# Layer two of a graph-network kernel: two looped stages written as one unrolled stage

### Which function is being tuned?

```python
x = x + (attn_out @ W_o + b_o)                      # end of layer 1 (heads divided by their softmax sums)
h = relu(layernorm(x))                              # layer 2
mask = (adj > 0); deg = mask.sum(-1)
agg = einsum('ij,bjf->bif', mask, h) / max(deg, 1)
x = x + relu(h @ W_self + b_self + where(deg > 0, agg @ W_neigh + b_neigh, 0))
h = relu(layernorm(x)) @ W                          # layer 3 starts: features, and two scores for each node
```

### What does the change do?

`nodes2` does all of it and `neighbours` is empty. All loops over batches are unrolled. While TensorE sums batch b, W_o, norm, transposes and the W_neigh/W_self projection of batch b+1 are put between row tiles, and so are norm 3, transposes and features of batch b-1. g, own and x2 stay in SBUF in two buffers each, and their stores and loads are gone. The sums have two PSUM slots where there were four. The bias b_o comes in by one bf16 matmul for each 512 columns (three rows that add up to it) in place of a GpSimd addition. The reciprocals of batch 0 are spread by TensorE from the tile that holds all of them; for batches 1 to 7 they come spread by DMA. The last batch's tail goes in quarters, with DVE and ACT sharing its copies.

```diff
     def nodes2: buffers
-        g = s.sb("g", [P, T, 2, F], F16)
-        own = s.sb("own", [P, T, F])
+        g = [s.sb(f"g{k}", [P, T, 2, F], F16) for k in range(2)]
+        own = [s.sb(f"own{k}", [P, T, F]) for k in range(2)]
-        sum_ps = s.ps("sum_ps", [P, SLOTS, BANK])          # SLOTS = 4
+        sum_ps = s.ps("sum_ps", [P, 2, BANK])
+        y_ps = s.ps("y_ps", [P, BANK])
+        h_ps = s.ps("h_ps", [P, BANK])
     TensorE
-            def divide(b):
...
-                    nc.tensor.matmul(ry_ps[:, q % 2, :], sel[:].rearrange("k h d -> k (h d)"), rz[:, q * BANK:(q + 1) * BANK],
-                                     start=True, stop=True).then_inc(spread, 1)
+            def project(b, q):
+                pe.wait_ge(divided, CH * b + q + 1)
+                if not (first(b) and q == 0):
+                    pe.wait_ge(x2_done, CH * b + q)
+                nc.tensor.matmul(y_ps[:], ones[:], bo_rows[:].rearrange("p t f -> p (t f)"), start=True, stop=False, skip_group_check=True)
+                for t in range(4 * q, 4 * q + 4):
+                    mm = nc.tensor.matmul(y_ps[:, (t % 4) * P:(t % 4 + 1) * P], ot[:, t * P:(t + 1) * P], wo[:],
+                                          start=False, stop=True, skip_group_check=True)
+                mm.then_inc(y_done, 1)
+            def turn(b, k):
+                more, follows = not last(b), not first(b)
+                turns2 = {9: (0,), 10: (1,), 11: (2,), 12: (3,)}
+                pairs = {10: (0,), 11: (1,), 12: (2, 3), 13: (4, 5), 14: (6, 7)}
+                for it in range(T):
+                    neighbour_sum(b, k, it)
+                    if it < CH and more:
+                        project(b + 1, it)
+                    if it in (4, 5) and follows:
+                        turn3(b - 1, 2 * (it - 4))
+                        turn3(b - 1, 2 * (it - 4) + 1)
+                    if 6 <= it < 6 + TH and follows:
+                        features3(b - 1, it - 6)
+                    if more:
+                        if it == 12:
+                            features2(b + 1, 2)
+                            features2(b + 1, 3)
+                            turn2(b + 1, 3)
+                            continue
+                        for q in turns2.get(it, ()):
+                            turn2(b + 1, q)
+                        for r in pairs.get(it, ()):
+                            features2(b + 1, r)
     DVE
+            def turn(b, k, half):
...
+                for it in range(T):
+                    mean(b, k, half, it)
+                    if it == 1 and follows:
+                        shifts3(b - 1)
+                    if it < CH and more:
+                        add_x1(b + 1, 1 - k, it)
+                    if it == CH - 1 and more:
+                        stats2(b + 1)
+                    if it == 6:
+                        residual(b, k, 0)
+                    if it == 7 and more:
+                        shifts2(b + 1)
+                    if it == 8:
+                        residual(b, k, 1)
+                    if it == 9 and not (isinstance(b, int) and b >= B - 2):
+                        divide(b + 2)
...
+                        for r in lows.get(it, ()):
+                            low(b + 1, 1 - k, r)
+                    if it == 12:
+                        residual(b, k, 2)
+                residual(b, k, 3)
+                stats3(b)
     SyncE
-                sp.dma_start(rz[:], io["sums"][bass.ds(b, 1)].rearrange("one p n -> p (one n)")).then_inc(heads_loaded, 16)
+                for hd in range(HEADS):
+                    sp.dma_start(rz[hd * HD:(hd + 1) * HD, :],
+                                 io["sums"][bass.ds(b, 1), hd, :].partition_broadcast(HD)).then_inc(heads_loaded, 16)
     all engines
-            with pe.Fori(0, B - 1) as b:
+            for b in range(B):
+                turn(b, b % 2)
```

More of the change, by code:

```diff
@@ L1332, in nodes2 @@
 def nodes2(nc, io, keep):
-    GB = 4
+    E = F + 2
+    THREES = [range(t, min(t + 3, T)) for t in range(0, T, 3)]
+    TH = len(THREES)
+    PAIRS = T // 2
+    PARTS = HEADS + 1
+    CHAIN = NORM_STEPS + 1
     with ExitStack() as stack:
         s = Scope(nc, stack, "p2")
-        ot = s.sb("ot", [P, N])
         all_sums = s.sb("all_sums", [P, BANK])
-        rz = s.sb("rz", [HEADS, N])
-        sel = s.sb("sel", [HEADS, HEADS, HD])
+        ot, rz = s.sb("ot", [P, N]), s.sb("rz", [P, N])
@@ L1352, in nodes2 @@
+        hT3 = s.sb("hT3", [P, N])
+        h = s.sb("h", [P, T, F + 1])
+        dots = s.sb("dots", [P, T, 2])
         wo = s.sb("wo", [P, F])
         wns = s.sb("wns", [P, 2 * F])
+        w = s.sb("w", [P, E])
+        w_rows = s.sb("w_rows", [P, F])
+        a_cols = s.sb("a_cols", [P, 2])
         bo, bs, bn = s.sb("bo", [P, F]), s.sb("bs", [P, F]), s.sb("bn", [P, F])
+        bo_part = [s.sb(f"bo_part{k}", [P, F], BF16) for k in range(3)]
+        bo_left = s.sb("bo_left", [P, F])
+        bo_rows = s.sb("bo_rows", [P, 4, F], BF16)
@@ new lines, in nodes2, with rounds, first, last @@
+        tail_done, tail_kept = s.sem("tail_done"), [s.sem(f"tail_kept{k}") for k in range(2)]
+        h_done, h_kept, scores_kept, h_stored = s.sem("h_done"), s.sem("h_kept"), s.sem("scores_kept"), s.sem("h_stored")
+        block = s.block()
+        def rounds(eng, turn):
+            for b in range(B):
+                turn(b, b % 2)
+        def first(b):
+            return isinstance(b, int) and b == 0
+        def last(b):
+            return isinstance(b, int) and b == B - 1
+        def spread(q):
+            return sum_ps[:, q, :] if q < 2 else g_ps[:, q - 2].rearrange("p two f -> p (two f)")
@@ L1404, in _ @@
+            def turn(b, k):
+                if not (isinstance(b, int) and b >= B - 2):
+                    sp.wait_ge(y_done, CH * (b + 2))
+                    load_heads(b + 2)
+                    sp.wait_ge(x2_done, CH * (b + 2))
+                    load_x1(b + 2)
+                if not first(b):
+                    store_h(b - 1)
+                store_x3(b, k)
             across = io["sums"].rearrange("b h (c n) -> (b h c) n", n=BANK)
             sp.dma_start(all_sums[:], across).then_inc(sums_loaded, 16)
+            sp.dma_start(bo[:], io["L1_gnn_b_o"][0:1, :].partition_broadcast(P)).then_inc(bo_in, 16)
@@ L1416, in _ @@
[L1416 to L1421, removed]
+            sp.wait_ge(y_done, CH)
+            load_heads(1)
+            sp.wait_ge(x2_done, CH)
+            load_x1(1)
+            for b in range(B):
+                turn(b, b % 2)
+            for k in range(2):
+                sp.wait_ge(tail_kept[k], TH // 2)
+            sp.dma_start(io["h_nodes"][bass.ds(B - 1, 1)].rearrange("one p t f -> p (one t) f"), h[:]).then_inc(h_stored, 16)
@@ L1423, in _ @@
+            for k in range(2):
+                sp.wait_ge(x3_stored[k], 8 * B)
+            sp.wait_ge(h_stored, 16 * B)
         @block.gpsimd
         def _(pool):
-            nc.gpsimd.memset(minus_half[:], -0.5).then_inc(consts_ready, 1)
[L1426 to L1445, removed]
+            def root2(b):
+                if not first(b):
+                    pool.wait_ge(normed2, CH * b)
+                norm_root(nc, pool, tmp2, minus_half[:], rstd2[:], chain2, b * CHAIN + NORM_STEPS, rooted2)
+            def root3(b):
+                if not first(b):
+                    pool.wait_ge(normed3, b)
+                norm_root(nc, pool, tmp3, minus_half[:], rstd3[:], chain3, b * CHAIN + NORM_STEPS, rooted3)
@@ L1449, in divide @@
             def divide(b):
-                dve.wait_ge(heads_loaded, 32 * (b + 1))
+                dve.wait_ge(heads_loaded, 16 * (PARTS * b + 1))
                 for q in range(CH):
[L1452 to L1482, removed]
@@ new lines, in stats2, with shifts2, low @@
+            def stats2(b):
+                dve.wait_ge(chain2, b * CHAIN + 1)
+                norm_stats(nc, dve, st2, tmp2, chain2, b * CHAIN + 1)
+            def shifts2(b):
+                norm_shift(nc, dve, tmp2, rstd2[:], shift2[:], chain2, rooted2, b + 1)
+            def low(b, k, r):
+                pair = slice(2 * r, 2 * r + 2)
+                dve.wait_ge(hi_done, PAIRS * b + r + 1)
+                nc.vector.tensor_tensor(g[k][:, pair, 1, :], g_ps[:, r % 2, :, 0:F], g[k][:, pair, 0, :], ALU.subtract).then_inc(lo_done, 1)
+                nc.vector.tensor_tensor(own[k][:, pair, :], g_ps[:, r % 2, :, F:2 * F], bias[:, pair, :], ALU.add).then_inc(own_done, 1)
@@ new lines, in mean @@
+            def mean(b, k, half, it):
+                if it == 0 and not first(b):
+                    dve.wait_ge(x3_stored[k], 16 * half)
+                dve.wait_ge(summed, T * b + it + 1)
+                nc.vector.scalar_tensor_tensor(out=x3[k][:, it, :], in0=sum_ps[:, it % 2, 0:F], scalar=keep["rdeg"][:, it:it + 1],
+                                               in1=own[k][:, it, :], op0=ALU.mult, op1=ALU.add).then_inc(part_done, 1)
```

(190 more changed lines are left out.)

433 lines of the change are left out of this document (153 added, 280 removed).

### What does the profiler show before the change?

The page is one execution under the profiler, slowest core; times in us unless marked ns, Lnnn a source line. Parts: engine busy times, 40 slices in busy tenths (PEclk is TensorE's granted clock), DMA queues, the critical chain, the costliest instruction groups (busy, mean ns, idle before and its releaser), DMA issues. The chain is left out here.

```text
span 3910.8 us, 71249 instructions
## 1 busy us (share of the span) xinstructions
PE 3535.3 (90%) x21228; PEld 1849.5 (47%) x21228; DVE 3162.2 (81%) x7145; ACT 1732.2 (44%) x3560; POOL 1820.8 (47%) x854
## 2 busy tenths in 40 slices
PE   5669999666999999999999999999968799789999
PEld 4669999441111111111111111111116599689999
DVE  6768888658999989999898998989967555367777
ACT  7811111552656656566565665656625423311100
POOL 2300000113888878888888887888843101100000
PEclk8779999886999999999999999999977799899999
DMA  6422121462100110001101010100125534221211
GB/s 238 168 100 82 50 87 50 154 232 104 27 19 14 29 27 27 21 12 29 27 27 26 8 27 27 27 23 11 28 90 210 199 144 155 101 91 68 82 65 45
DMA packets 66868, 288.66 MB, mean 74 GB/s; under 512 B 12483, under 2 KB 14917, under 8 KB 47045
## 3 DMA queue, kind: packets, MB, share of 16 engines
q1 hardware_dynamic: 64228, 267.55, 19.5%
q0 software_dynamic: 2304, 16.84, 1.0%
HBM read 174.12 MB, written 110.23 MB: 73 GB/s over the span
## 5 line engine op out<-in xcount | busy, mean ns | idle before, releaser
L1327 POOL TENSOR_TENSOR a_w<-a_w,keep_mask_t 128x1024 f32<-128x1024 f32 x768 | 1635.7, 2155 | 407.2 <-ACT a_w L1314 407.1
L1263 DVE CUSTOM_DVE_ANT_0 a_mx_ps<-a_mx_ps,a_mbias 128x512 f32<-128x512 f32 x2112 | 1389.4, 719 | 142.1 <-PE a_mx_ps L1189 129.6
L1314 ACT ACTIVATE a_w<-a_sc_ps 128x512 f32<-128x512 f32 x2048 | 1111.4, 595 | 812.3 <-PE a_sc_ps L1231 810.9
L1205 PE MATMUL a_o_ps<-a_w,a_v 128*33 128x512 f32 x4096 | 1083.6, 609 | 5.7 <-POOL a_w L1327 5.7
L839 PE MATMUL g_acc<-g_hv,g_w 128*128 128x129 f32 x8192 | 924.5, 276 | 36.4 <-ACT g_hv L797 24.8
L839 PEld LDWEIGHTS g_acc<-g_hv,g_w 128*128 128x128 f32 x8192 | 923.1, 193 | 38.1 <-DVE g_w L776 38.1
L776 DVE SCALAR_TENSOR_TENSOR g_w<-g_row,keep_s,keep_mask_t 128x1024 f32<-128x1024 f32 x512 | 647.2, 1282 | 203.7 <-PE g_acc L839 184.4
L1231 PE MATMUL a_sc_ps<-a_qs,a_ks 97*128 97x512 f16 x2048 | 634.4, 392 | 0.0
L1189 PEld LDWEIGHTS a_mx_ps<-a_ks,a_qs 32*128 32x128 f16 x2112 | 94.8, 91 | 893.9 <-DVE a_mx L1263 469.3
L1189 PE MATMUL a_mx_ps<-a_ks,a_qs 32*128 32x512 f16 x2112 | 411.3, 396 | 77.5 <-DVE a_mx L1263 33.4
L1276 DVE TENSOR_TENSOR a_w<-a_w,keep_mask_t 128x1024 f32<-128x1024 f32 x256 | 460.2, 1798 | 0.7
(11 more groups left out here) (178 smaller groups left out, 2278.2 us busy)
## 6 DMA issues: line engine op xcount, KB each, us to landing
p_x<-x SPq DMA_DIRECT2D x24, 1024.0 KB, 8.3
g_h<-h_nodes SPq DMA_DIRECT2D x16, 1032.0 KB, 6.2
p_adj_in<-in_adj SPq DMA_DIRECT2D x16, 1024.0 KB, 7.8
g_row<-u_rows SPq DMA_DIRECT2D x32, 512.0 KB, 7.3
a_v<-v SPq DMA_DIRECT2D x18, 528.0 KB, 3.6
a_ks<-k_hi SPq DMA_DIRECT2D x72, 128.0 KB, 2.8
a_qs<-q_hi SPq DMA_DIRECT2D x72, 128.0 KB, 3.0
v<-p_v SPq DMA_DIRECT2D x8, 1056.0 KB, 6.8
```

The costliest lines, as they stand in the source:

```text
L1205: mm = nc.tensor.matmul(o_ps[2 * HD * a:2 * HD * a + HD + 1, c % 2, :], v[u][:, jt, a, :], w[:, g % PB, a, :], start=(jt == 0), stop=(jt = ...
L1263: last = nc.vector.tensor_tensor_reduce(out=mx_ps[:, buf, a, :], in0=mx_ps[:, buf, a, :], in1=mbias[:, t, kc * BANK:(kc + 1) * BANK], scal ...
L1314: nc.scalar.activation(w[:, g % PB, a], sc_ps[:, n % SB], ACT.Exp, scale=SCALE).then_inc(exp_done, 1)
L1327: nc.gpsimd.tensor_tensor(w[:, g % PB], w[:, g % PB], keep["mask_t"][:, jt, c * BANK:(c + 1) * BANK].unsqueeze(1).to_broadcast([P, 2, BANK ...
```

### What were the times without the change?

| what | us |
|---|---|
| median of 3 runs (lowest, highest) | 3907.07 (3902.5, 3911.31) |
| profiled execution: its own time, its span | 3912.55, 3910.8 |
| mean granted TensorE clock of the span | 0.939 |
| `nodes2`, read from the trace | 2880 to 3122 |
| `neighbours` up to the last matmul of its sums | 3122 to about 3389 |
| its tail, then layer 3's first instruction | 3389 to 3419.7 |
| last batch's features start, and end | 3406.3, 3412.4 |

### Faster or slower?

Run time went down by 2.5%.

The changed kernel took 3810.71 us (median of 4 runs, 3807.11 to 3814.44), the kernel before 3907.97 us beside it: a ratio of 0.9753, 95% interval 0.9736 to 0.9769, 97 us faster. The profiled execution has a span of 3808.4 us, against 3910.8.

A forecast was written before the change was run, and what follows sets the result against it. The first stage was taken as bound by hand-overs between TensorE, VectorE and DMA, the second by TensorE alone. Opening 68, slow start 3, work 363, stalls 12, tail 25 make 471 us against 540: 3838 us, range 3815 to 3868.

The forecast's parts named there:

- the one forecast: First stage: its TensorE work moves into the second stage's stream, which was full and at clock 1.00.
- the tail: After the last batch's sums: done in quarters, put at 25 us instead of 31.
- the opening: Reciprocals and batch 0 up to its low halves, mostly at the low clock: put at 68 us.
- TensorE sets the pace of the merged stage: Merged sums: priced by TensorE's work at full clock, 363 us, with 12 us allowed for stalls.
- the forecast's way to a slower kernel: Merged stage: stalls at every tile, clock near 0.81, 375 us become about 463; some 3940 us; slower given 0.03.
- the sum: Both stages and tail: 68 + 3 + 363 + 12 + 25 = 471 us against 540.
- TensorE's work in 8 batches: Merged stage at full clock: sums 224, layer 3's work 43, next batch's work 96; 363 us.
- stalls, and a slow start of the sums: Merged sums: 12 us for VectorE's lag and norm 3, 3 us for a slow first few microseconds.

### Why the direction was right and the gain was put 28 us too low

The main cause of the 97 us is the one forecast: the first stage's work went between the row tiles of the sums. In the kernel before, the stage of the mask's sums kept TensorE full at clock 1.00. In the stage ahead of it TensorE was idle for 74 of 242 us, at a mean clock of 0.74. From TensorE's first matmul to its last that stage took 203 us for 8 batches; in the changed kernel the same work takes 43 us for batch 0 and, between row tiles, 13.1 us for each of the others, 135 in all. These 68 us are the largest part of the 99 that the traces differ by when the 4 us that layer 1 ended earlier are left out. With all else left as changed but the next batch's work put behind the 16 row tiles, the kernel took 3969.2 us, 158 us more than the changed kernel and 62 more than the one before. That order is stricter than the old one, 33 us between two batches' sums where the old first stage took 23.8 us a batch; even at 23.8 it would come to about 3905 us, an estimate. So without the interleaving, merging, unrolling and staying in SBUF gain next to nothing here. Unrolling alone left the old kernel at 3906.46 us against 3907.3.

In a batch of the old first stage TensorE was busy 20.3 of 23.8 us, at a mean clock of 0.78. By starts at clock 1.00 its work would take 15.7 us, 3.5 of them the spread of the reciprocals. So of the nearly 11 us that each batch saves, some 3.5 are the spread, now done by DMA, some 3.4 are waits and some 4.6 the lower clock, less 0.9 us for the bias: an estimate.

The rest of the gain lies outside the interleaving. TensorE's first matmul comes 14.9 us after layer 1's last instead of 29.7, because batch 0's heads are no longer loaded behind the trip of the reciprocals to DRAM and their spread starts from the tile at hand. The 14.0 us between the two stages are gone; 10.3 of them were a wait for a weight's load and 3.0 a wait for g. And the tail is 7.0 us shorter. The forecast had these three only inside its terms for the opening and the tail.

"TensorE sets the pace of the merged stage" was right. With one projection issued twice the sums grew by 47 us for 112 matmuls of 0.43 us; with 26.4 us more for VectorE the time stayed at 3811.15 us. The clock was 0.99 over the merged stage, so the forecast's way to a slower kernel (stalls at every tile and a clock near 0.81) did not come about.

The step that failed is the sum: 471 us for opening, sums and tail, where the trace has 441. Its largest mis-sized term is the opening, put at 68 us and measured at 55.9. All four terms were put too high, so nothing cancelled:

| term | forecast | measured |
|---|---|---|
| opening, from 2880 to the first row tile | 68 | 55.9 (51.9, and 4.0 us because the stage began earlier) |
| TensorE's work in 8 batches | 363 | about 353 |
| stalls, and a slow start of the sums | 12 + 3 | 8 |
| tail | 25 | 24.0 (3292.9 to 3316.9) |

- The opening. The forecast gave 68 us as one figure without parts, on the ground that the clock is mostly low. The clock was indeed mostly low, 0.65 on average, and is not the main reason for the miss. It was 0.84 while W_o began, and the first two W_o quarters took 1.05 us each; with the spread replaced by a DMA trip it was 0.50 there, each quarter took 1.91 us, and W_o as a whole took 1.6 us longer. What the trace has in place of the 68 us, from layer 1's last matmul on, is 14.9 us until the reciprocals are ready, 5.4 us of spread, and 37.6 us from the first W_o matmul to the first row tile (57.9 together, as 2880 lies 2 us behind that matmul in the kernel before). Which of these the forecast had too long stays open, since it prices none of them. The spread by TensorE is worth some 9 us in batch 0: with the DMA trip the first row tile comes 10.4 us later and the kernel takes 9.4 us more.
- TensorE's work. The forecast took prices from the busy time of groups at the end of a stretch: 1.50 us for 6 tiles of features, 1.04 for 8 transposes. Start to start they cost 1.34 (twice 0.67) and 0.88, since the last matmul's end is overlapped by the next group. By starts a full turn costs 27.9 (sums, 16 of 1.745) + 4.4 (W_o with bias, 4 of 1.11) + 1.8 (transposes, 4 of 0.44) + 6.9 (projection, 4 of 1.73) + 5.3 (layer 3: 2 of 0.88, 5 of 0.67 and 0.23), 46.4 us before rounding, instead of 47.8; eight batches make 8 x 27.9 + 7 x 18.5 = 353.
- The stalls. The forecast gave 12 us to VectorE's lag behind two sum slots and to a norm that comes just in time for row tile 4, and 3 us to a slow start. It took VectorE to be busy some 40 us of a full turn; it was busy 32.9 us (3021.44 to 3067.80). The sums waited for it 0.5 us in all, and they started at clock 1.00, 1.0 us after the projection of batch 0. The norm was the stall that did come, but only in the last turn, where no projection fills in: there TensorE waits 3.5 us for it, and the next row tile runs at the low clock, 3.62 us instead of 1.91.

The tail in quarters was sized well: 24.0 us against 31.0 before.

One part of the gain had no place in the forecast. In the kernel before GpSimd added the bias to x1 in 4.5 us for each batch, and in 7 batches VectorE's shift, 0.17 us by itself, ran beside it and took 4.47. ScalarE's norm waits for the shift; VectorE's divisions for the next batch stand behind it, and TensorE waited 3.1 us a batch for them. With the bias brought by a matmul, and x1's load moved behind that of the heads, the old kernel took 3883.14 us, 24.2 us less; some 19 us of that are the shorter batches and some 3 the moved load. The forecast named only the spread and the DRAM trip as removed. This did not spoil its sum, which was built from the new stage's terms; it would have spoiled one built by taking savings from the old stage's time.

The mechanism is one the Trainium skill states ("SBUF — State Buffer", Who interferes with whom): VectorE and GpSimd share a pair of SBUF ports as an exclusive lock, and a VectorE instruction with two SBUF inputs contends with a GpSimd one that reads SBUF. The shift has two SBUF inputs and ended with the addition, at 2976.4; by that rule, the trace agrees. On loops the Trainium skill says that taken branches can stall the instruction fetch ("Runtime: NRT & Kernel Launch", Instruction fetch mechanics); no run here shows a cost of it in these two stages, where unrolling gave a ratio of 0.9999 (0.9989 to 1.0008).

Left open: what the dropped DRAM trips are worth alone, as no run put them back. The profile of the kernel before bears on it: between 2941 and 3084 no engine waited for a DMA, and TensorE's sums waited for the load of g once, 3.0 us. How much of the 49 us of TensorE time that went away shows in the total is also not isolated: 43.5 of it is the spread, which for 7 batches is now done by DMA; since TensorE's work went one to one into the time, keeping it at full clock would cost about 4 x 0.87 us a batch (2 x 0.43, the step between its two halves at the end of the opening's spread), an estimate of 24 us.

### What carries over to other kernels?

Where one stage keeps an engine full and its neighbour leaves the same engine idle in hand-overs, the neighbour's work can go between the full stage's tiles, and the merged stage is priced by that engine's work alone; here 203 us of such work came down to 135. Read where the gaps lie before giving them to one cause: of TensorE's 74 idle us in the old first stage, some 28 were one wait at its start and 10 one wait at its end. Price work from start to start in a running stream: the busy time of a group counts an end that the next group hides (3% here, 10 us of 363). And look for a short instruction whose duration has two values: here 0.17 and 4.47 us, the longer one only beside an addition on another engine, and no wait in the profile named it.

### What did the runs show of the hardware?

- A 128x16 VectorE instruction with two SBUF inputs took 4.47 us beside a 4.51 us GpSimd addition of 128x2048, and ended with it; 0.17 us without. The engine waiting behind it in the end was TensorE, 3.1 us a batch.
- In the merged stream a matmul with 256 moving columns of f16 and bf16 weights takes 0.109 us (1.745 for 16), one of 512 bf16 columns 0.22 us (3029.98 to 3030.20), and one of 256 f32 columns 0.43 us (1.73 for 4).
- The granted clock was 0.50 in each of the seven gaps of the run without interleaving, where TensorE waited 7.5 us for a norm. 5.4 us of spreading matmuls ahead of W_o were followed by two W_o quarters at the high level and two at the low one; without them all four ran at the low one, which made W_o 1.6 us longer.
